# An adaptive-norm block with a gated scan and experts: statistics taken further ahead, bias split moved, held gate split, end of the scan reordered

## The diff under test

The norm stage gets a semaphore for each batch's x, takes statistics of x three batches ahead, finishes each batch's second statistics in its own step, and does the splitting of the gate's bias into three bfloat16 parts after the norms; the first two held gates take their bias as one fp32 product. The third held gate is split into two halves, one of them inside the scan's first step. At the scan's end the verdict's product goes ahead of the remaining side work, x1 of batch 1 goes behind z of batch 0, and three residual pieces of the last batch go to places around z.

```diff
-        in_x = [sem(f"in_x{k}") for k in range(B // 2)]
+        in_x = [sem(f"in_x{b}") for b in range(B)]
...
-        N_X = 4
+        N_X = 2
+        AHEAD = 3
...
-        RES_IN_SCAN = RES_FULL + 2 * (B - RES_FULL) - 1
+        RES_IN_SCAN = RES_FULL + 2 * (B - 1 - RES_FULL)
+        RES_ALL = RES_IN_SCAN + 2
...
             # GpSimd, in the scan's steps
                 for half in range(2):
-                    step += 1
-                    pool.wait_ge(step_in, min(step, SWEEP_STEPS))
-                    residual(b, 256 * half, 256)
-                for half in range(2):
                     if b == B - 1 and half == 1:
                         break
                     step += 1
-                    pool.wait_ge(step_in, min(step, SWEEP_STEPS))
+                    pool.wait_ge(step_in, step)
+                    residual(b, 256 * half, 256)
+                for half in range(2):
+                    if b == B - 1:
+                        break
+                    step += 1
+                    pool.wait_ge(step_in, step)
                     residual_add(b, 256 * half, 256)
...
             prepare_rstd(0)
+            pool.wait_ge(z_done, 1)
+            residual(B - 1, 256, 256)
+            residual_add(B - 1, 0, 256)
             prepare_lo(0, 0)
             prepare_rstd(1)
             residual_add(B - 1, 256, 256)
...
             # VectorE, the norms (the bias split stood ahead of these lines before, and stands behind them now)
+            def step(b, par):
+                dve.wait_ge(z1_done, b + 1)
+                v.scalar_tensor_tensor(out=h_all[:, b, :, :], in0=row(R_CA1, b), scalar=1.0, in1=h_all[:, b, :, :],
+                                       op0=ALU.add, op1=ALU.mult).then_inc(h_chain, 1)
+                dve.wait_ge(h_chain, b + 1)
+                v.tensor_tensor(h_all[:, b, :, :], h_all[:, b, :, :], row(R_SA, b), ALU.add).then_inc(h_done, 1)
+                dve.wait_ge(h_done, b + 1)
+                spread(lambda j: h_all[:, b, j, :], stats2[:, par], spread2)
+                dve.wait_ge(spread2, b + 1)
+                wait(dve, shape2, b - 1)
+                moments(1, par, stats2, moments2)
+            def look_ahead(b, par):
+                dve.wait_ge(in_x[b], 16 * N_X)
+                spread(lambda j: x_all[:, b, j, :], stats1[:, par], spread1)
+                dve.wait_ge(spread1, b + 1)
+                wait(dve, shape1, b - 1)
+                moments(0, par, stats1, moments1)
+            for b in range(AHEAD):
+                look_ahead(b, b % 2)
...
+            for b in range(B):
+                if b == 2:
+                    dve.wait_ge(rows_act, 4)
+                step(b, b % 2)
+                if b + AHEAD < B:
+                    look_ahead(b + AHEAD, (b + AHEAD) % 2)
...
-            step(0, 0, False, True)
-            step(1, 1, True, True)
...
             # VectorE, end of the scan
+            dve.wait_ge(x1_part, 2)
+            first_stats(slice(1, 2))
             dve.wait_ge(verdict_mm, 1)
             v.tensor_copy(again[:, :], bank[0:1, SCAN[0], 0:1]).then_inc(verdict, 1)
             dve.wait_ge(v_done, 1)
             first_x1(slice(2, 4)).then_inc(x1_done, 1)
-            dve.wait_ge(x1_part, 2)
-            first_stats(slice(1, 2))
...
-            dve.wait_ge(res_done, RES_IN_SCAN)
-            dve.wait_ge(v_done, 2)
-            v.tensor_tensor(h_all[:, 1, :, :], v_t[:, :, :], h_all[:, 1, :, :], ALU.add).then_inc(x1_done, 1)
             dve.wait_ge(rstd3_done, 1)
             for j in range(NT):
                 done = v.tensor_scalar(z[:, j, :], x1_first[:, j, :], rs3[:, j:j + 1], mr3[:, j:j + 1], ALU.mult, ALU.add)
                 if j % 2:
                     done.then_inc(z_done if j == 3 else z_half, 1)
+            dve.wait_ge(res_done, RES_IN_SCAN)
+            dve.wait_ge(v_done, 2)
+            v.tensor_tensor(h_all[:, 1, :, :], v_t[:, :, :], h_all[:, 1, :, :], ALU.add).then_inc(x1_done, 1)
...
             # TensorE
-            def hold_gate(b):
+            def hold_gate(b, tiles=range(NT)):
                 to = bank[:, HELD_B[b], :]
-                mm(to, ones3[:, :], bg_rows[:, :].unsqueeze(1).broadcast_to([3, NT, P]), start=True, stop=True)
-                for j in range(NT):
+                if b < 2:
+                    mm(to, ones_col[0:1, 0:1].broadcast_to([1, P]), bg3[0:1, :].unsqueeze(1).broadcast_to([1, NT, P]), start=True, stop=True)
+                else:
+                    pe.wait_ge(bg_done, 1)
+                    mm(to, ones3[:, :], bg_rows[:, :].unsqueeze(1).broadcast_to([3, NT, P]), start=True, stop=True)
+                for j in tiles:
...
-            hold_gate(2)
-            keep_warm(bank[:, MISC[1], :], 1)
+            hold_gate(2, range(NT // 2))
...
             seed(by_group(bank[:, SCAN[0], 0:COLS]), drive4[:, :, 0, :], True).then_inc(step_mm, 1)
+            for j in range(NT // 2, NT):
+                done = mm(bank[:, HELD_B[2], j * P:(j + 1) * P], xn_all[:, 2, j * P:(j + 1) * P], wg_sb[:, :],
+                          start=False, stop=True, skip_group_check=True)
+            done.then_inc(held_mm, 1)
...
                 if n == 1:
                     pe.wait_ge(delta_out, GROUPS)
-                if n <= N_WEIGHTS:
+                elif n <= N_WEIGHTS:
                     keep_warm(bank[:, SCAN[n % 2], :], 1, 256)
...
+            pe.wait_ge(step_in, SWEEP_STEPS)
+            mm(bank[0:1, SCAN[0], 0:1], differ_p[:, :], ones_col[:, :], start=True, stop=True).then_inc(verdict_mm, 1)
             for n in LEFT:
                 side(n)
-            pe.wait_ge(step_in, SWEEP_STEPS)
-            mm(bank[0:1, SCAN[0], 0:1], differ_p[:, :], ones_col[:, :], start=True, stop=True).then_inc(verdict_mm, 1)
```

More of the change, by code:

```diff
@@ L388, in _ @@
             for b in range(B):
-                sp.dma_start(x_all[0:HALF, b, :, :], x_halves[b, 0]).then_inc(in_x[b // 2], 16)
+                sp.dma_start(x_all[0:HALF, b, :, :], x_halves[b, 0]).then_inc(in_x[b], 16)
             sp.dma_start(gb_col[:, 0:1], ln_gamma.unsqueeze(1)).then_inc(in_affine, 16)
@@ L422, in spread_weights @@
                     if n == 0 and g == 0:
-                        sp.wait_ge(res_done, RES_IN_SCAN + 1)
+                        sp.wait_ge(res_done, RES_ALL)
                         for k in range(EARLY, FIRST):
@@ L554, in prepare_x1 @@
                 if n == B - 1:
-                    pool.wait_ge(res_done, RES_IN_SCAN + 1)
+                    pool.wait_ge(res_done, RES_ALL)
                 pool.wait_ge(v_done, n + 1)
@@ L628, in _ @@
             for b in range(2):
-                act.dma_start(x_all[HALF:P, b, :, :], x_halves[b, 1]).then_inc(in_x[0], 16)
+                act.dma_start(x_all[HALF:P, b, :, :], x_halves[b, 1]).then_inc(in_x[b], 16)
             act.wait_ge(pool_const, 1)
@@ L635, in _ @@
             for b in range(2, B):
-                act.dma_start(x_all[HALF:P, b, :, :], x_halves[b, 1]).then_inc(in_x[b // 2], 16)
+                act.dma_start(x_all[HALF:P, b, :, :], x_halves[b, 1]).then_inc(in_x[b], 16)
             def take_rows(k):
@@ L903, in _ @@
                           .broadcast_to([P, GROUPS, BG, 2 * S])).then_inc(ga_done, 1)
[L906 to L935, removed]
-            dve.wait_ge(rows_act, 2)
-            step(0, 0, False, True)
-            step(1, 1, True, True)
[L940 to L948, removed]
+            dve.wait_ge(rows_act, 2)
+            for b in range(B):
[4 more added lines that the diff above has]
+                    look_ahead(b + AHEAD, (b + AHEAD) % 2)
             dve.wait_ge(ga_rep_mm, 1)
@@ L964, in _ @@
             done.then_inc(z2_done, 1)
+            dve.wait_ge(pool_const, N_SETUP_CONST)
+            chain(v.tensor_tensor(bg_rest[:, 0, :], bg3[:, :], bg_part[:, 0, :], ALU.subtract))
+            chain(v.tensor_copy(bg_part[:, 1, :], bg_rest[:, 0, :]))
+            chain(v.tensor_tensor(bg_rest[:, 1, :], bg_rest[:, 0, :], bg_part[:, 1, :], ALU.subtract))
+            v.tensor_copy(bg_part[:, 2, :], bg_rest[:, 1, :])
+            chain(v.tensor_scalar_mul(bg_mix[:, :], bg_part[:, 0, :], ident[0:3, 0:1]))
+            chain(v.scalar_tensor_tensor(out=bg_mix[:, :], in0=bg_part[:, 1, :], scalar=ident[0:3, 1:2], in1=bg_mix[:, :],
+                                         op0=ALU.mult, op1=ALU.add))
+            v.scalar_tensor_tensor(out=bg_rows[:, :], in0=bg_part[:, 2, :], scalar=ident[0:3, 2:3], in1=bg_mix[:, :],
+                                   op0=ALU.mult, op1=ALU.add).then_inc(bg_done, 1)
             for g in range(GROUPS):
@@ L1082, in prepare_stats @@
                 dve.wait_ge(x1_done, n + 1)
-                wait(dve, stats3_done, n)
                 for j in range(NT):
@@ L1367, in project @@
                     done.then_inc(proj_done, 1)
-            def hold_gate(b):
+            def hold_gate(b, tiles=range(NT)):
                 to = bank[:, HELD_B[b], :]
```

(10 more changed lines are left out.)

## The computation

```python
mod = (silu(c) @ wmod).reshape(B, 6, 1, -1)      # sa, ca, ga, sb, cb, gb
h = layernorm(x) * (1 + ca) + sa                 # first norm, modulated
# attention part
xn = layernorm(h) * ln_gamma + ln_beta           # second norm
delta = sigmoid(xn @ w_delta + b_delta); drive = xn @ w_in + b_in
gate = sigmoid(xn @ w_gate + b_gate)
h_t = tanh((h_{t-1} * delta_t) @ A + drive_t)    # scan over 512 steps, 16 states
attn = (hs @ C) * gate + h
x = x + ga * attn
# expert part
h = layernorm(x) * (1 + cb) + sb
x = x + gb * experts(h)                          # router, top 6, 32 experts, 8 zero experts
```

## The kernel as it stood

| | us |
|---|---|
| time, median of 3 runs | 385.86 (385.84 to 385.87) |
| time of the profiled execution | 385.85 |
| its span | 384.1 |
| TensorE busy with matmuls | 364.5 (95%) |
| VectorE busy | 283.1 (74%) |
| ScalarE busy | 247.1 (64%) |
| GpSimd busy | 250.8 (65%) |
| mean granted TensorE clock, share of full | 0.982 |

### One profiled run, no edit

The page is one execution under the profiler, slowest core; times in us unless marked ns, Lnnn a source line. Parts: engine busy times, 40 slices in busy tenths (PEclk is TensorE's granted clock), DMA queues, the critical chain, the costliest instruction groups (busy, mean ns, idle before and its releaser), DMA issues.

```text
span 384.1 us, 6177 instructions
## 1 busy us (share of the span) xinstructions
PE 364.5 (95%) x1754; PEld 285.4 (74%) x1754; DVE 283.1 (74%) x770; ACT 247.1 (64%) x469; POOL 250.8 (65%) x287
## 2 busy tenths in 40 slices
PE   8369999989999999999999999999999999999995
PEld 5244587766868878878888888888878887888883
DVE  5898467466799669676966895598669866967663
ACT  4799766456947675857686577647575757655551
POOL 4687866537968666765766586568656856666562
PEclk9859999999999999999999999999999999999999
DMA  7792000000786951892399039914971695189401
GB/s 224 150 191 42 1 2 0 2 2 14 201 177 156 211 107 34 203 213 51 68 222 208 18 85 222 181 28 106 216 152 29 162 210 102 34 198 212 85 0 30
DMA packets 27627, 43.70 MB, mean 114 GB/s; under 512 B 2813, under 2 KB 8128, under 8 KB 27592
## 3 DMA queue, kind: packets, MB, share of 16 engines
q1 hardware_dynamic: 26856, 42.10, 52.2%
q10 hardware_dynamic: 736, 1.18, 1.0%
HBM read 40.64 MB, written 2.64 MB: 113 GB/s over the span
## 4 chain that ended last, share of the span: by engine, by line
PE 82%; ACT 5%; DVE 3%; issue 2%; POOL 1%; POOLq 0%; DVEq 0%; ACTq 0%
PE bank L1524 23%; PE bank L1526 22%; PE bank L1525 22%; ACT xn_all L662 2%; PE bank L1459 2%; PE bank L1508 2%; PE bank L1407 2%; ACT h_all L654 2%; PE bank L1429 1%; PE bank L1435 1%; PE bank L1412 1%; PE bank L1520 1%; PE bank L1365 1%; PE bank L1544 1%; PE bank L1500 1%
## 5 line engine op out<-in xcount | busy, mean ns | idle before, releaser
L590 POOL TENSOR_TENSOR act_lo<-gu_raw,act_hi 128x512 fp32r<-128x512 f32 x127 | 164.7, 1304 | 89.6 <-ACT act_hi L774 82.4
L1179 DVE TENSOR_TENSOR bank<-gu_raw,bank 128x512 f32<-128x512 f32 x125 | 86.2, 691 | 62.5 <-ACT gu_raw L781 34.8
L774 ACT ACTIVATE act_hi<-gu_raw 128x512 fp32r<-128x512 f32 x128 | 80.4, 628 | 55.2 <-DVE gu_raw L1200 45.3
L781 ACT ACTIVATE gu_raw<-bank 128x512 f32<-128x512 f32 x128 | 75.2, 588 | 45.4 <-PE bank L1526 45.2
L1524 PE MATMUL bank<-h_hi,w_hi 128*128 128x512 f32 x254 | 103.6, 408 | 0.7 <-DVE gu_raw L1200 0.6
L1526 PE MATMUL bank<-h_hi,w_lo 128*128 128x512 f32 x254 | 100.7, 396 | 0.0
L1525 PE MATMUL bank<-h_lo,w_hi 128*128 128x512 f32 x254 | 100.5, 396 | 0.0
L1524 PEld LDWEIGHTS bank<-h_hi,w_hi 128*128 128x128 f32 x254 | 47.9, 188 | 13.2 <-DVE gu_raw L1200 1.6
L1526 PEld LDWEIGHTS bank<-h_hi,w_lo 128*128 128x128 f32 x254 | 47.8, 188 | 11.4
L1525 PEld LDWEIGHTS bank<-h_lo,w_hi 128*128 128x128 f32 x254 | 47.8, 188 | 9.8
L1524 PE MATMUL bank<-act_hi,w_hi 128*128 128x512 f32 x128 | 51.1, 399 | 0.1
(11 more groups left out here) (197 smaller groups left out, 510.1 us busy)
## 6 DMA issues: line engine op xcount, KB each, us to landing
scan_in<-kept_w SPq DMA_DIRECT2D x16, 512.0 KB, 13.1
route_own<-kept_w SPq DMA_DIRECT2D x16, 512.0 KB, 14.0
x_all<-kept_w SPq DMA_DIRECT2D x14, 512.0 KB, 6.0
rows_room<-kept_w SPq DMA_DIRECT2D x14, 512.0 KB, 9.8
gu_raw<-_L_ffn_gate_up_proj_dram SPq DMA_DIRECT2D x4, 512.0 KB, 9.6
rows_room<-kept_w SPq DMA_DIRECT2D x8, 256.0 KB, 7.5
out_dram<-dn_raw SPq DMA_DIRECT2D x15, 128.0 KB, 2.3
x_all<-in_L_attn_x_dram ACTq DMA_DIRECT2D x8, 128.0 KB, 4.8
```

The lines of the kernel that those rows point to most:

```text
L590: g.tensor_tensor(act_lo[:, p % 4, :], act4[:, p % 4, :], act_hi[:, p % 4, :].bitcast(F32), ALU.subtract).then_inc(lo_done, 1)
L774: a.activation(act_hi[:, slot, :], act4[:, slot, :], ACT.Identity).then_inc(hi_done, 1)
L781: a.activation(silu_g[:, q % 3, :], bank[:, GATE_B[p % 2], :], ACT.Silu).then_inc(silu_done, 1)
L1179: v.tensor_tensor(bank[:, UP_B[p % 4], :], silu_g[:, q % 3, :], bank[:, UP_B[p % 4], :], ALU.mult).then_inc(gated_done, 1)
```

## Timing with the edit

The kernel now needs 0.81% more time.

With the change the kernel takes 389.28 us (387.68 to 390.36, 6 runs), before it 385.85 us beside it; the ratio is 1.0081, with a 95% interval of 1.0052 to 1.0109. It is slower by 3.4 us in the medians, and by 3.1 us by the ratio. The profiled execution is the shortest of the six, 387.68 us with a span of 386.0 us, so what follows shows less of the loss than the median has; where the other runs lost the rest, no trace shows.

What follows compares the result with a forecast made beforehand. The prediction held that waits across engines set the order in three stretches where no engine is full. Gains of 1.6 + 0.3 + 0.5 = 2.4 us were to take 385.86 to 383.4 us, range 382.2 to 385.0 us.

Steps and rivals of the forecast that it cites:

- What the move of the split costs: Norm stage front: dropping the bias split there counted within about 2 us regained by ScalarE; no cost priced behind the norms.
- TensorE's clock: Scan: fewer fillers, lower clock, 24 steps each some 0.2 us longer, 4.8 us less 2.4, 388.3 us; slower 0.08.
- Norms: Norm stage: earlier statistics of x shorten ScalarE's wait; the last normalization, at 41.65 us before, starts about 1.6 us earlier.
- Seam to the scan: Between norms and scan: half the third gate's matmul records and one filler leave the scan's front; worth 0.3 us.
- End of the scan: Scan's end: earlier verdict, x1 addition no longer beside GpSimd's multiplication, residual pieces may delay the low part; net 0.5 us.

## Looking back

### Why the prediction was wrong

It forecast a gain of 2.4 us; the kernel became 3.4 us slower in its median, by a ratio of 1.0081. The main cause is the move of the bias split, seven small VectorE instructions, from the front to the place behind the norms. There it met the GpSimd instructions that make the residual (h * ga + x) of batches 0 and 1. Four of the seven then lasted 1.17 to 1.37 us in place of 0.21 to 0.34 us, the split took 6.0 us in place of 2.0 us, and drive (the scan's input), which comes behind it on VectorE, was ready 2.33 us later than before though the norms ended 1.11 us earlier.

Point by point:

- **What the move of the split costs: the step that failed.** The prediction took the split off the front as pure relief ("drops the split from the front") and did not price it at its new place. Its own time of 2.0 us was not the trouble, as VectorE had stood 1.93 us waiting for TensorE's projection there: with GpSimd held back, drive began 3.04 us after the last normalization had begun, just as before the change. What was not hidden is the company: GpSimd was working without a break on operands in SBUF. The prediction knew this effect elsewhere, as it counted a gain at the scan's end from an addition that no longer runs beside a GpSimd multiplication; it did not ask the same of the split. With GpSimd's residual work held back until the split was done, and nothing else changed, the same instructions took 2.0 us and the kernel 384.82 us (ratio 0.9985, interval 0.9965 to 1.0006). With the split put back in front it took 385.83 us (ratio 1.0003). The kernel before, given only the moved split and the fp32 bias products, took 392.04 us (ratio 1.0162); in its trace 2.99 us were lost ahead of the split, where ScalarE waited for one of those products and the gate behind it at TensorE's lower clock, so that it shows the meeting again but not its price.
- **Why they hold each other up.** In the trace each long VectorE instruction ends 0.07 to 0.14 us after the GpSimd instruction that had started ahead of it, whatever its own size: an instruction on 3 partitions of 128 elements took up to 1.37 us, and one on 128 x 128 elements, met in the scan's first step when GpSimd's work came later, took 1.24 us. The Trainium skill, page "SBUF — State Buffer", section "Who interferes with whom", states that the two engines share one pair of ports, that the first to start holds it for its whole instruction, and that VectorE needs it for two inputs in SBUF and for casts in certain modes. The trace agrees: the cast took 1.25 us in place of 0.21 us, the subtraction of two SBUF operands 1.37 us in place of 0.28 us.
- **TensorE's clock.** The prediction named the lower clock as the strongest way to a loss and put it down to the fewer filler matmuls, 0.2 us for each of 24 steps, a price that no row shows. The clock did fall, but for another reason and in two steps only: TensorE was idle for 2.96 us behind the split, and the first two steps took 1.10 and 0.43 us more. In the two kernels without the meeting (GpSimd held back, split put back in front), which had as few fillers, the granted clock of that stretch (48 to 56 us) was 1.00, and with the change 0.79. With fillers in the wait and the meeting left in, it was 1.00 too, and the kernel took 386.93 us (ratio 1.0037): less loss, but still a loss.
- **Norms, 1.6 us forecast.** The mechanism was right: ScalarE's wait for the statistics of batch 2 fell from 2.27 to 0.77 us. The size was 1.11 us. ScalarE's first pass over batch 2 began 2.61 us earlier than before, but its second pass over batch 5 only 0.43 us earlier, behind a wait of 1.00 us for GpSimd, whose multiplication there took 0.73 us in place of 0.20 us beside a VectorE instruction: the same meeting, with GpSimd the one that waits. Before, ScalarE had waited 0.58 us one pass later, and with the change it did not.
- **Seam to the scan, 0.3 us forecast.** From drive to the first tanh the difference shrank by 0.30 us. In the kernel with the split put back in front, the seam from the last normalization to the first tanh was 0.40 us shorter than before.
- **End of the scan, 0.5 us forecast.** It gave 0.84 us. Of that, 0.45 us came up to the start of batch 1's product (the verdict is read earlier), and 0.44 us up to z, batch 0's normalized input of the experts, as GpSimd's multiplication took 0.20 us in place of 0.65 us once the x1 addition stood behind z; with the residual pieces on GpSimd, 0.05 us went again up to the expert loop's first product with the low part.

These last three terms come to 2.25 us in the profiled execution, close to the 2.4 us of the sum, in part by luck, as the norms gave 0.49 us less than forecast and the scan's end 0.34 us more. Even with the meeting out of the way they do not show as such a gain in the timed runs: the residual work, held back, met the first steps of the scan (the first tanh started 1.30 us earlier than before, the last one at 76.45 us, 76.42 us before), and with the split in front the statistics started later, so that the norms kept 0.28 us of their gain. Whether the rest of the change is worth the 1.0 us that one span showed with the split put back in front stays open, as the runs spread over more than that: the kernel before alone had spans from 382.9 to 385.8 us. The traces show 1.9 us of loss at the end of the span and the medians 3.4 us; both kernels without the meeting are back at the time before, so all of it goes with the meeting, but where the last 1.5 us arise is not shown.

### What to carry to other kernels

Before an instruction is moved into a gap of its engine, look at what the neighbour that shares its ports does in that gap: seven instructions of 0.2 to 0.3 us became 6.0 us beside a GpSimd stream of 1.3 us instructions. The gap itself was free: without the meeting the split fitted into it. What runs over the end of a gap is not free when the instruction behind it feeds TensorE: here the idle time was paid again in TensorE's clock, with 1.53 us in the next two steps. And moving the GpSimd work instead moved the meeting: check what it meets next.

### What the runs showed of the hardware

In these traces the cost of a meeting went by what was left of the other engine's instruction and not by the size of the blocked one: VectorE's held-up instructions of the split ended 0.07 to 0.14 us behind GpSimd's, and an addition of the router on 128 x 160 elements 0.18 us behind. Either engine can be the one that waits: of two meetings of the router's addition with a GpSimd subtraction, the addition took 1.46 us in one and 0.33 us in the other, where the GpSimd instruction took 1.46 us in place of about 1.3 us. In each of these two the record that starts first, by 0.01 us, is that of the engine that did not wait. That is no sure way to read a trace: in the norms GpSimd's multiplication took 0.73 us though its record starts 0.01 us ahead of VectorE's.

An idle stretch of 2.96 us on TensorE was followed by the lower clock in the scan's first steps; with 2.97 us of filler matmuls in it the granted clock of those steps was 1.00.

The fp32 product with one row and 512 columns is two records in the trace, together 1.12 us at the higher clock and 2.07 us at the lower, while the bfloat16 product with three rows took 0.39 and 0.60 us.
